# First attention's band mask: elementwise minimum on the exponentials in place of mask matmuls

## The diff under test

The mask matmul of each of the 128 fills with f = 0 or 1 goes, and so does its mask tile. VectorE instead takes, once per group, the minimum of the exponentials of the band block with a tile `keepT` that holds 3e38 where a key is kept and 0 elsewhere. `products(g)` waits for it. VectorE does group 0 before stage C's division, groups 1 and 2 before `divide1(a, 0)`, and group 3 behind it.

```diff
-        MASKS = {"mask_q0": ("causal",) * 4, "mask_k0": ("bandT",) * 2}
+        MASKS = {"mask_q0": ("causal",) * 4}
...
+            def keep_band(a, g):
+
+                dve.wait_ge(exp1, N_T1 * a + 3 * g + 2)
+                p = PT1[:, g, 0:2, :].rearrange("p f (u w q) -> p (f u) w q", u=2, w=2)[:, :, 1, :]
+                nc.vector.tensor_tensor(p, p, cst("keepT").unsqueeze(1).broadcast_to([P, 4, P]), ALU.min)\
+                    .then_inc(band1, 1)
+
...
                     norm(1, Y2, ln2, N_LN2 * b, 2)
+                if on("A", t):
+                    keep_band(a, 0)
                 if on("C", t):
                     dve.wait_ge(pv3, c + 1)
...
                     norm(2, X2, ln2b, N_LN2B * b, 0)
                 if on("A", t):
+                    keep_band(a, 1)
+                    keep_band(a, 2)
                     divide1(a, 0)
+                    keep_band(a, 3)
...
-                        mm(bank[:, u * S:u * S + S], k1[:, h, 0:P], q1[:, h, :], start=(u == 0), stop=False,
-                           skip_group_check=True)
-                    last = mm(bank.rearrange("p (u w q) -> p u w q", u=2, w=2)[:, :, 1, :], identb[:],
-                              masks["mask_k0"][:].rearrange("p (u q) -> p u q", u=2), start=False, stop=True,
-                              skip_group_check=True)
+                        last = mm(bank[:, u * S:u * S + S], k1[:, h, 0:P], q1[:, h, :], start=True, stop=True)
...
                 pe.wait_ge(select1, N_SEL1 * a + 2 * g + 1)
+                pe.wait_ge(band1, 4 * a + g + 1)
...
-    put("bandT", band.T)
+    put("keepT", np.where(band.T == 0.0, 3.0e38, 0.0))
```

More of the change, by code:

```diff
@@ L70 @@
 _at = 0
-for _name, _n in (("ident", 128), ("band", 128), ("causal", 128), ("bandT", 128),
+for _name, _n in (("ident", 128), ("band", 128), ("causal", 128), ("keepT", 128),
                   ("pick1", H1), ("pick3", H3)):
@@ L190, in build @@
         qk3_ready, exp3 = sem("qk3_ready"), sem("exp3")
-        low1, y3_ready, select1, x1b_ready = (
-            sem(n) for n in ("low1", "y3_ready", "select1", "x1b_ready"))
+        low1, y3_ready, select1, x1b_ready, band1 = (
+            sem(n) for n in ("low1", "y3_ready", "select1", "x1b_ready", "band1"))
         rstd_ready = [sem(f"rstd_ready{i}") for i in range(4)]
@@ L1069, in run @@
                 if fixed(t) and t == 1:
-                    pe.wait_ge(const_ready, 10)
+                    pe.wait_ge(const_ready, 8)
                     pe.wait_ge(pool_ready, 8)
```

## What the kernel has to compute

```python
diff = q_pos[:, :, None] - kt_pos[:, None, :]
mt = (diff >= 0) & (diff < W) & (kt_pos[:, None, :] >= P)      # W = 128, P = 16
neg = jnp.asarray(-1000000000.0, sg.dtype)
scores = jnp.concatenate([jnp.where(mg[None, None], sg, neg), jnp.where(mt[None, None], st, neg)], axis=-1)
attn = jax.nn.softmax(scores, axis=-1)
out = jnp.einsum('bhcqk,bhckd->bhcqd', attn, vcat)
...
x = _layernorm(x + _L0_attn_ref(x, L0_attn_w_qkv, L0_attn_w_out), axis=-1)
```

## Baseline

| what | value |
|---|---|
| median of three runs | 788.3 us (785.92 to 790.0) |
| the profiled execution | 787.78 us |
| its span | 786.1 us |
| PE (TensorE matmul) busy | 679.7 us, 86% |
| PEld (weight loads) busy | 488.4 us, 62% |
| DVE (VectorE) busy | 503.6 us, 64% |
| ACT (ScalarE) busy | 372.5 us, 47% |
| POOL (GpSimd) busy | 277.4 us, 35% |
| chain that ended last | PE 71%, ACT 9%, issue 7%, DVE 6%, DMA 3% |

### Its profile

One profiled execution on the slowest core, in us unless ns is written; L12 is line 12 of the kernel. 1 busy time (PEld: TensorE's weight loads), 2 busy tenths in 40 slices (PEclk: granted clock), 3 DMA queues, 4 the chain that ended last, 5 costly groups with the idle time before them and its releaser, 6 DMA issues.

```text
span 786.1 us, 18131 instructions
## 1 busy us (share of the span) xinstructions
PE 679.7 (86%) x6192; PEld 488.4 (62%) x6192; DVE 503.6 (64%) x1834; ACT 372.5 (47%) x817; POOL 277.4 (35%) x492
## 2 busy tenths in 40 slices
PE   3288799999999999999999999999999999878664
PEld 2155476676666676666666676667766676656443
DVE  4245366776876767667767767677767677654532
ACT  2041544646373645546463746455464736345231
POOL 3041342525253343425252533425252625325020
PEclk8598899999999999999999999999999999989865
DMA  6965462909190744619091826437190918100000
GB/s 181 159 90 72 75 88 53 123 21 143 34 126 31 98 76 77 98 49 125 20 141 35 96 58 98 77 66 108 40 135 22 141 34 100 47 12 15 2 13 14
DMA packets 94510, 58.82 MB, mean 75 GB/s; under 512 B 5296, under 2 KB 89968, under 8 KB 94448
## 3 DMA queue, kind: packets, MB, share of 16 engines
q1 hardware_dynamic: 94448, 58.09, 46.9%
HBM read 41.30 MB, written 16.78 MB: 74 GB/s over the span
## 4 chain that ended last, share of the span: by engine, by line
PE 71%; ACT 9%; issue 7%; DVE 6%; DMA 3%; SPq 2%; POOL 1%; DVEq 0%; ACTq 0%; POOLq 0%
PE misc L780 10%; PE misc L786 10%; PE acc L981 6%; PE acc L780 4%; PE row_ps L848 4%; PE col_ps L1006 3%; PE acc L1034 3%; PE row_ps L780 3%; PE col_ps L954 2%; ACT XN L542 2%; PE misc L794 2%; PE misc L913 2%; PE row_ps L1014 2%; PE row_ps L840 2%; ACT P L503 2%
## 5 line engine op out<-in xcount | busy, mean ns | idle before, releaser
L394 POOL TENSOR_TENSOR parts<-rest,parts 128x512 bf16<-128x512 f32 x32 | 39.3, 1229 | 221.2 <-ACT parts L450 221.2
L401 POOL TENSOR_TENSOR rstd<-vare,minus_half 128x2 f32<-128x2 f32 x64 | 44.5, 696 | 177.8 <-DVE nmean L591 177.8
L655 DVE CUSTOM_DVE_ANT_0 unused<-row_ps,CST 128x256 f32<-128x256 f32 x256 | 92.4, 420 | 7.9 <-issue 7.5
L386 POOL TENSOR_SCALAR_AFFINE_SELECT PT<-PT 128x512 f32<-128x512 f32 x128 | 81.2, 635 | 0.0
L780 PE MATMUL acc<-XT,W 128*128 128x256 f32 x256 | 75.0, 401 | 5.4 <-DMA XT<-in_xT 5.4
L531 ACT ACTIVATE PT<-col_ps 128x512 f32<-128x512 f32 x128 | 69.6, 598 | 15.1 <-PE col_ps L1008 15.0
L645 DVE TENSOR_REDUCE nmax<-row_ps 128x4 f32<-128x512 f32 x64 | 43.4, 678 | 37.8 <-PE row_ps L843 32.7
L741 DVE RECIPROCAL rsum<-acc 128x128 f32<-128x128 f32 (+1 forms) x64 | 36.9, 615 | 47.3 <-PE acc L981 47.3
L1006 PE MATMUL col_ps<-Q,K 128*128 128x256 bf16 x256 | 48.3, 281 | 19.7 <-ACT PT L531 17.4
L469 ACT ACTIVATE parts<-acc 128x512 bf16<-128x512 f32 x32 | 19.1, 596 | 79.0 <-PE acc L780 78.5
L780 PEld LDWEIGHTS acc<-XT,W 128*128 128x128 f32 x256 | 44.5, 197 | 13.7 <-DMA W<-in_w_qkvT 5.4
(11 more groups left out here) (145 smaller groups left out, 1827.0 us busy)
## 6 DMA issues: line engine op xcount, KB each, us to landing
parts_dram<-parts SPq DMA_DIRECT2D x32, 384.0 KB, 3.0
Q<-parts_dram SPq DMA_DIRECT2D x96, 128.0 KB, 5.4
K<-parts_dram SPq DMA_DIRECT2D x96, 128.0 KB, 8.7
XT<-in_xT SPq DMA_DIRECT2D x16, 256.0 KB, 10.2
XR<-in_x SPq DMA_DIRECT2D x16, 256.0 KB, 2.8
CT<-in_ctxT SPq DMA_DIRECT2D x16, 256.0 KB, 10.1
out<-OUT SPq DMA_DIRECT2D x16, 256.0 KB, 3.4
W<-in_w_qkvT SPq DMA_DIRECT2D x1, 512.0 KB, 3.6
```

The source lines that it names most:

```text
L386: nc.gpsimd.affine_select(p, p, [[0, 4], [1, P]], ALU.is_ge, fill_zero, base=0, channel_multiplier=-1).then_inc(select1, 1)
L401: nc.gpsimd.tensor_tensor(rstd[:, i, :], vare[:, i, :], minus_half[:], ALU.pow)\
L655: last = nc.vector.tensor_tensor_reduce(unused[:, h, :], row_ps[:, j % 2, u * S:u * S + S], mask_last[:], -1.0, 3.0e38, ALU.add, ALU.min, ...
```

## Timing with the edit

The kernel now needs 1.0% more time.

The changed kernel took 796.0 us (median of four runs, 794.61 to 797.92) against 788.5 us for the kernel before on the same chip: a ratio of 1.010, 95% interval 1.0066 to 1.0135. That is 7.5 us slower, inside the range of 793 to 816 us, and about half of the 14 to 17 us that the sum gave.

A forecast was written before the change was run, and what follows sets the result against it. TensorE bounds the program, but runs nearly level with ScalarE and VectorE where the change acts. 1.0 us late, less 0.2, plus 0.3 to 0.5, over 13 steps gives 14 to 17 us more: 803 us, range 793 to 816.

The forecast's parts named there:

- the sum: Stage A's second half: 1.0 us late, less 0.2, plus 0.3 to 0.5, over 13 steps: 14 to 17 us.
- The second minimum comes behind VectorE's chain, and products(1) start late: Stage A's second half: the second minimum follows VectorE's division chain, so products(1) start at 359.3 instead of 358.30.
- 1.0 us late: Start of products(1): 354.0 + 4.5 + 0.7 + 0.1 = 359.3, against 358.30 before.
- All that TensorE has behind it moves with it, less 0.2 us for the masks of the last group: TensorE behind products(1), up to the output projection: moves 1.0 us later, less 0.2 us for masks removed there.
- 0.3 to 0.5 us for contention and the fourth minimum: VectorE: contention with GpSimd's selects and the fourth minimum behind divide1 add 0.3 to 0.5 us a step.
- 14 to 17 us in all: Whole program: 1.1 to 1.3 us a step, in the 13 steps in which all stages run.
- 780 us if the minima fit into VectorE's waits: Other side: later TensorE waits absorb the second minimum's delay, masks return 0.5 us a step; chance of faster 0.13.
- The rival that VectorE's added load counts wherever it lies: Experiments' rival on VectorE: cost goes by added load; 786 us without second and fourth minimum; no chance given.

## Review

### Why the prediction had the direction right and the size too large

The forecast was 803 us, in a range of 793 to 816; the changed kernel took 796.0.

The main cause. The kernel became 7.5 us slower (788.5 to 796.0 us) because two of the four minima of a step (the pipeline's turn of one sequence through each stage) hold up TensorE. The second one is queued on VectorE behind 4.3 us of other stages' work, and the matmuls of head group 1 by their values, products(1), start 0.86 us later than without it; the fourth runs at the same time as a small GpSimd operation ahead of the causal selects of the last group, which then takes 0.69 instead of 0.19 us, and that group's products(3) wait for the select behind it. With these two minima left out the kernel took 779.8 us and a step 42.96 instead of 44.03 us. The other two cost 0.16 us a step together. Against the 1.23 us that all four cost stands what the removed mask matmuls give: without masks and without minima the kernel took 776.6 us and a step 42.80 us, 0.52 less than before the change. 1.23 - 0.52 is the measured growth of a step, 0.71 us.

Point by point:

- "The second minimum comes behind VectorE's chain, and products(1) start late": right, and the larger part. Leaving out this minimum alone took 0.65 us off the step and brought the kernel to 788.2 us.
- "1.0 us late": this is the term that was mis-sized. From the step's first scores to products(1) it was 6.54 us before and 7.08 after, 0.54 late. The sum had added 0.12 us for a late start of the division, and it came 0.04 late (2.12 us behind the first scores before, 2.16 after). It had taken over 4.5 us for the chain behind it, and the chain took 4.3: a 128x2 operation in it (L590, vare) took 0.40 us in every steady step before, ending with a GpSimd select beside it, and 0.17 after, where that select ends 0.2 us earlier in the step. The minimum began 0.09 us before the last instruction ahead of it was over, and from its start to products(1) it was 0.74 us instead of the 0.8 of the sum. These four, 0.08, 0.24, 0.09 and 0.06 us, make up the missing 0.46 us but for rounding.
- "All that TensorE has behind it moves with it, less 0.2 us for the masks of the last group": right. The third attention's projections moved by 0.31 us when only this hold was left (12.42 to 12.73 us behind the first scores, with the fourth minimum left out): 0.54 less 0.22.
- "0.3 to 0.5 us for contention and the fourth minimum": the size was right, and partly by luck: with the fourth minimum alone left out the step was 0.38 us shorter, but the mechanism was right only by half. The fourth minimum was forecast to come late behind the division of the first heads; it was on time, waiting 0.51 us itself for the exponentials. What it cost is the collision with GpSimd. The minima themselves were hardly lengthened (median 0.69 us, over 0.7 in the first two steps alone, at worst 1.15): it was GpSimd that waited.
- "14 to 17 us in all": twelve steady steps cost 8.5 us instead of the 13 to 16 that they would at 1.1 to 1.3, the start 1.6 more, and the end of the program gave 2.4 back. That part took 113.3 us before and 110.9 after, at a granted clock of 0.81 and 0.83. Over the seven traces of this study it lay between 107.8 us (0.86) and 113.3 us (0.81), so nothing is built on it.
- "780 us if the minima fit into VectorE's waits": the 0.5 us a step that the masks were to give back there had no working, and it fits the 0.52 measured. With the first and third minimum alone the kernel took 779.8 us, but that this meets the 780 is luck: of the 7.6 us between the profiled runs only 4.4 lie in the twelve steps, and the end of the program, at a higher granted clock, made up the rest. The two do nearly fit. The first lies in a gap of VectorE's, idle for 1.38 us ahead of it until the exponentials were there; it starts the division 0.26 us later than without minima (1.90 and 2.16 us behind the first scores), and the chain behind the division ends only 0.02 later (6.41 and 6.43), since vare then takes 0.17 instead of 0.40 us. No matmul waits directly for the third, but it runs beside the root on GpSimd that the layernorm needs (1.06 us, without minima 0.69), and the last group's exponentials, which ScalarE takes behind that layernorm, start 0.28 us later than without minima (8.89 and 8.61).

The rival that VectorE's added load counts wherever it lies is out: half of the minima carry 87% of the cost (1.07 of 1.23 us a step). Their place is no simple cure either. With the second minimum ahead of the layernorm statistics its wait was gone, and the kernel took 799.6 us, since the statistics, the root on GpSimd, ScalarE's layernorm and the last group's exponentials queue up behind it in that order. An order of VectorE's list in which all four minima stay and none delays TensorE was not found here, and no other was tried.

### What to carry to other kernels

A mask taken off a busy engine is worth what its matmuls held on the path (here 0.52 of 0.88 us a step), and what replaces it costs what its queue makes others wait, not its own time: 0.69 us of work in a wait put the chain behind it off by 0.02 us, and as much behind a chain cost 0.65 us a step. Before moving work to an engine with idle time, look for the idle time at the very place in its list, between the moment the input is there and the moment the consumer is ready. And look at what runs on the engine beside it at that moment: the third engine, which the change does not touch, can be the one that pays.

### What the runs showed of the hardware

The minimum on VectorE, an elementwise operation with two inputs in SBUF, held up GpSimd's operations beside it, and where a GpSimd select came first, VectorE was held up.

```profile
L686 DVE TENSOR_TENSOR PT<-PT,CST x64: 677/692/1151, 50.1 to 719.4; 128x512 f32<-128x512 f32 x64
...
L381 POOL TENSOR_TENSOR pool_fence<-minus_half x128: 190/196/701, 50.2 to 720.7; 128x1 f32<-128x1 f32 x128
```

These are lines of single tiles of the changed kernel, min/median/max ns. In the kernel before, the 128 small operations of GpSimd lay between 188 and 195 ns; now those that start just behind a minimum last as long as it does: at 410.09 us the one that began 0.05 us after the fourth minimum took 0.69. By the starts of what follows: the select behind it came 0.14 us after it before the change (361.97 to 362.11) and 0.65 us after it now (410.09 to 410.74). The root beside the second and third minima went from 0.69 to 1.06 us. The other way round, with the second minimum moved up, it began 0.18 us into a select and took 0.99 instead of 0.69 us. In the kernel before, vare, which reads a single tile, began 0.27 us into a select (357.66 and 357.93) and took 0.40 us, to within 0.04 us of the select's end; after the change it began 0.49 us into it (405.15 and 405.64) and took 0.17.

The Trainium skill, "SBUF — State Buffer", section "SBUF: two separate sides", states this as an exclusive lock on a port pair that VectorE, with two SBUF inputs against a GpSimd operation that reads SBUF, and GpSimd share: whichever starts first keeps it for the whole instruction. The numbers above agree for the small operation, which waited for the end of the minimum. For the minimum moved up they agree in direction: it took 0.30 us longer, though 0.46 us of the select were left when it began. What part of GpSimd's root is held, which grew by 0.37 us only, no run here shows.
